# Time-warping distance in four skewed column blocks on 16 partitions, and the weights of later stages loaded early

## The diff under test

Each row of costs is cut in 4 blocks of 128 columns; lane `4k + b` holds block `k` of sequence `b`. In step `i` lane `4k + b` does row `i - k`, so there are 35 steps, and a shuffle across partitions passes the last cell of each block to its right neighbour. Distances and costs move in 16 smaller DMAs each, over two issue queues; the shifted costs are made by a shuffle of VectorE in place of DMAs; the table of next entries is moved in halves. Weights get tiles that live longer, and the loads of eleven stages are issued in the norm ahead of time warping (some expert weights in later norms). The zero fill of `nparts` moves from the softmax stage to the projection.

```diff
+class Early:
+    def load(self, dst, src):
+        self.moves.append((dst, src))
+        self.total += 16
+    def issue(self, queue):
+        for dst, src in self.moves:
+            queue.dma_start(dst, src).then_inc(self.loaded, 16)
...
 def norm_stage(...):
         @block.sync
         def _(sp):
+            for group in early:
+                group.issue(sp)
...
 def dtw_stage(nc, K, early):
-        drow = s.sb("distance_rows", [NB, CTX, SEQ])
-        R = s.sb("costs", [NB, CTX + 1, W])
+        drow = s.sb("distance_rows", [LANES, STEPS, BLOCK])
+        R = s.sb("costs", [SHUFFLED, STEPS + 1, BLOCK + 1])
...
+        def to_lane(queue, k, b):
+            queue.dma_start(drow[k * NB + b:k * NB + b + 1, k:k + CTX, :].rearrange("o i j -> o (i j)"),
+                            dist[b * CTX:(b + 1) * CTX, k * BLOCK:(k + 1) * BLOCK]).then_inc(moved, 16)
+        def from_lane(queue, k, b):
+            queue.dma_start(own[b * CTX:(b + 1) * CTX, 1 + k * BLOCK:1 + (k + 1) * BLOCK],
+                            R[k * NB + b:k * NB + b + 1, k + 1:k + 1 + CTX, 1:]).then_inc(back, 16)
...
-            row(0, 0.0)
-            with ve.Fori(1, CTX) as i:
-                row(i, BIG)
-            ve.wait_ge(back, 32 * NB)
+            for i in range(STEPS):
+                ve.wait_ge(rows, i)
+                ve.tensor_tensor(m[:], R[0:LANES, i, 1:], R[0:LANES, i, 0:BLOCK], ALU.min).then_inc(mins, 1)
+                ve.stream_shuffle(R[:, i + 1, 0:1], R[:, i, BLOCK:BLOCK + 1], from_left).then_inc(passed, 1)
+                ve.wait_ge(mins, i + 2)
+                ve.wait_ge(passed, i + 1)
+                ve.tensor_tensor_scan(R[0:LANES, i + 1, 1:], m[:], drow[:, i, :], R[0:LANES, i + 1, 0:1] if i else left0[:],
+                                      ALU.min, ALU.add).then_inc(rows, 1)
+            ve.wait_ge(back, 16 * NB * BLOCKS)
+            ve.stream_shuffle(above[:, 1:], own[:, 1:], from_above).then_inc(passed, 1)
...
 def decoder(nc, A, out):
+        norm_stage(nc, K, "norm_ssm", X, XT, early=[E[n] for n in names])
+        dtw_stage(nc, K, E["dtw"])
...
+                norm_stage(nc, K, "norm_moe0", s.sb("h", [P, TILES, P]), XT, affine=E["norm_moe0"], early=[first])
...
+            norm_stage(nc, K, "norm_attn1", X, XT, early=[many])
```

More of the change, by code:

```diff
@@ L53, in block, with __init__, tile @@
         return self.ctx.enter_context(self.nc.Block())
+class Early:
+    def __init__(self, nc, layer, name):
+        self.layer, self.name, self.moves = layer, name, []
+        self.loaded, self.total = nc.alloc_semaphore(f"early_{name}"), 0
+    def tile(self, name, shape, dt=F32):
+        return self.layer.sb(f"{self.name}_{name}", shape, dt)
+    def load(self, dst, src):
[4 more added lines that the diff above has]
+            queue.dma_start(dst, src).then_inc(self.loaded, 16)
 def bc(ap, axis, n):
@@ L74, in norm_stage @@
         shift = s.sb("shift", [P, TILES])
-        gb = s.sb("affine", [P, 2])
-        counted, gathered, root, inverted, shifted, normed_v, normed_a, turned, stored, loaded = (s.sem(n) for n in (
-            "counted", "gathered", "root", "inverted", "shifted", "normed_vector", "normed_scalar", "turned", "stored", "loaded"))
+        counted, gathered, root, inverted, shifted, normed_v, normed_a, turned, stored = (s.sem(n) for n in (
+            "counted", "gathered", "root", "inverted", "shifted", "normed_vector", "normed_scalar", "turned", "stored"))
         halves = [(h, slice(h * HT, (h + 1) * HT)) for h in range(2)]
@@ L113, in _ @@
                 if affine is not None:
-                    ve.wait_ge(loaded, 32)
+                    gb = affine.gb
+                    ve.wait_ge(affine.loaded, affine.total)
                 for k in range(0, TILES // G, 2):
@@ L135, in _ @@
                 if affine is not None:
-                    ac.wait_ge(loaded, 32)
+                    gb = affine.gb
+                    ac.wait_ge(affine.loaded, affine.total)
                 for k in range(1, TILES // G, 2):
@@ L950, with dtw_stage @@
 BIG = 1e30
-def dtw_stage(nc, K, ctx_rows, ctx_t):
+def dtw_stage(nc, K, early):
     X, XT, ps, ones = K["X"], K["XT"], K["ps"], K["ones"]
     W = SEQ + 1
+    BLOCKS = 4
+    BLOCK = SEQ // BLOCKS
+    LANES, SHUFFLED = BLOCKS * NB, 32
+    STEPS = CTX + BLOCKS - 1
+    from_left = [i + LANES if i < NB else i - NB if i < LANES else i for i in range(SHUFFLED)]
+    from_above = [CTX - 1] + list(range(CTX - 1))
     with Stage(nc, "dtw") as s:
-        ctx = s.sb("ctx", [P, P])
-        ctxT = s.sb("ctx_t", [P, P])
+        ctx, ctxT = early.ctx, early.ctxT
         xsq = s.sb("x_squares", [P, TILES * P])
@@ L982, in dtw_stage @@
         path = s.sb("path", [P, SEQ])
-        loaded, iotas, squared, ab, dist_sq, rooted, moved, mins, rows, back, vec, moved2, looked, moved3, spread = (
-            s.sem(n) for n in ("loaded", "iotas", "squared", "products", "dist_sq", "rooted", "moved", "mins", "rows",
-                               "back", "vec", "moved2", "looked", "moved3", "spread"))
+        iotas, squared, ab, dist_sq, rooted, moved, mins, rows, back, vec, zeroed, framed, marked, passed, looked, moved3, spread = (
+            s.sem(n) for n in ("iotas", "squared", "products", "dist_sq", "rooted", "moved", "mins", "rows",
+                               "back", "vec", "zeroed", "framed", "marked", "passed", "looked", "moved3", "spread"))
@@ L988, in _ @@
         @block.sync
         def _(sp):
-            sp.dma_start(ctx[:], ctx_rows).then_inc(loaded, 16)
-            sp.dma_start(ctxT[:], ctx_t).then_inc(loaded, 16)
             sp.wait_ge(rooted, 1)
[L993 to L999, removed]
@@ L1000, in _ @@
-            sp.wait_ge(vec, 8)
-            for b in range(NB):
-                sp.dma_start(erow[b:b + 1].rearrange("o i j -> o (i j)"), enter[b * CTX:(b + 1) * CTX, :]).then_inc(moved2, 16)
+            sp.wait_ge(zeroed, 1)
+            for k in range(BLOCKS):
+                for b in range(0, NB, 2):
+                    to_lane(sp, k, b)
+            sp.wait_ge(framed, 1)
+            for k in range(BLOCKS):
+                sp.wait_ge(rows, k + CTX)
+                for b in range(0, NB, 2):
+                    from_lane(sp, k, b)
@@ L1003, in _ @@
+            sp.wait_ge(vec, 8)
+            for h in range(1, -1, -1):
+                for b in range(NB):
+                    lo = b * CTX + h * CTX // 2
+                    sp.dma_start(erow[b:b + 1, h * CTX // 2:(h + 1) * CTX // 2, :].rearrange("o i j -> o (i j)"),
+                                 enter[lo:lo + CTX // 2, :]).then_inc(moved2[h], 16)
             sp.wait_ge(looked, CTX)
@@ L1032, in _ @@
             ac.activation(xsq[:], XT[:], ACT.Square).then_inc(squared, 1)
-            ac.wait_ge(loaded, 32)
+            ac.wait_ge(early.loaded, early.total)
             ac.activation(csq[:], ctx[:], ACT.Square, accum_out=aa[:]).then_inc(squared, 1)
@@ L1036, in _ @@
             ac.activation(dist[:], dist[:], ACT.Sqrt).then_inc(rooted, 1)
+            ac.wait_ge(rooted, 1)
+            ac.wait_ge(zeroed, 1)
+            for k in range(BLOCKS):
+                for b in range(1, NB, 2):
+                    to_lane(ac, k, b)
+            ac.wait_ge(framed, 1)
+            for k in range(BLOCKS):
+                ac.wait_ge(rows, k + CTX)
+                for b in range(1, NB, 2):
+                    from_lane(ac, k, b)
         @block.vector
         def _(ve):
-            ve.wait_ge(loaded, 32)
+            ve.wait_ge(early.loaded, early.total)
             ve.tensor_scalar(ctxT[:], ctxT[:], -2.0, None, ALU.mult).then_inc(squared, 1)
             ve.memset(R[:, 0, :], BIG).then_inc(vec, 1)
-            ve.memset(R[:, 1:, 0:1], BIG).then_inc(vec, 1)
+            ve.memset(R[:, 1:, BLOCK:BLOCK + 1], BIG).then_inc(vec, 1)
+            ve.memset(own[:, 0:1], BIG).then_inc(framed, 1)
+            ve.memset(above[:, 0:1], BIG).then_inc(mins, 1)
             ve.wait_ge(vec, 2)
@@ L1149, in part @@
             return parts[:, t2, j, :, i, :]
[L1151 to L1162, removed]
         @block.tensor
@@ L1166, in _ @@
             pe.sem_inc(turned, CR)
-            pe.wait_ge(loaded, 16 * n_loads)
+            pe.wait_ge(early.loaded, early.total)
             if shared:
@@ L1534, in _, with out_weights, out_project_stage @@
                         copy_out(it - 1)
-def out_project_stage(nc, K, name, src, w_dram, b_dram):
+def out_weights(early, w_dram, b_dram=None):
+    early.w, early.b = early.tile("w", [P, P]), None
+    early.load(early.w[:], w_dram)
+    if b_dram is not None:
+        early.b = early.tile("b", [P, P])
+        early.load(early.b[:], b_dram.partition_broadcast(P))
+def out_project_stage(nc, K, name, src, early):
     X, ps, ident = K["X"], K["ps"], K["ident"]
@@ L1541, in out_project_stage @@
     with Stage(nc, name) as s:
-        w = s.sb("w", [P, P])
-        b = s.sb("b", [P, P])
+        w, b = early.w, early.b
         rec = s.sb("reciprocals", [P, TILES, AH])
```

(98 more changed lines are left out.)

226 lines of the change are left out of this document (114 added, 112 removed).

## The computation

```python
def _dtw_cost(D):
    row0 = jnp.cumsum(D[0])
    def row_step(prev_row, d_row):
        first = d_row[0] + prev_row[0]
        def col_step(left, inp):
            d_ij, up, diag = inp
            r = d_ij + jnp.minimum(jnp.minimum(up, left), diag)
            return (r, r)
        _, rest = lax.scan(col_step, first, (d_row[1:], prev_row[1:], prev_row[:-1]))
        ...
def _align_one(small, large):
    D = _pairwise_euclidean(small, large)
    R = _dtw_cost(D)
    i_idx, j_idx, valid = _backtrack(R, T_small, T_large)
    contrib = small[i_idx] * valid[:, None].astype(small.dtype)
    return jnp.zeros((T_large, d), dtype=small.dtype).at[j_idx].add(contrib)
...
x = _layernorm(x + _L0_attn_ref(x, ...), axis=-1)          # state-space layer
x = _layernorm(x + _L0_xattn_ref(ctx_1024, x), axis=-1)    # time warping
x = _layernorm(x + _L0_ffn_ref(x, ...), axis=-1)           # attention and 8 experts, top 2
x = _layernorm(x + _L1_attn_ref(x, ...), axis=-1)          # attention
x = _layernorm(x + _L1_xattn_ref(ctx_1024, ctx_1024, x, ...), axis=-1)  # cross attention
x = _layernorm(x + _L1_ffn_ref(x, ...), axis=-1)           # 64 experts, top 8
```

## Where the time went without the edit

| What | Value |
|---|---|
| time, median of 3 runs | 1841.18 us (1840.08 to 1849.19) |
| profiled execution: time, span, granted clock | 1845.0 us, 1843.2 us, 0.864 |
| TensorE, VectorE, ScalarE busy | 1327.6, 1107.6, 922.3 us |
| first row of costs begins / last one begins | 538.59 / 611.25 us |
| idle VectorE before the first lookup (line 1082) | 10.3 us, ended by a DMA |
| idle TensorE ended by a weight DMA, other late stages | lines 1724, 1628, 1939, 1176, 1563: 4.5, 4.3, 4.2, 4.0, 3.9 us |
| idle TensorE at line 1366, both attention stages | 6.5 us, ended by a memset of GpSimd |
| duration of one DMA issue on SyncE's queue, around 696 us | 0.35 and 0.43 us |

### One profiled run, no edit

How to read it: one execution, slowest core, us unless ns; L and a number is a source line. 1 busy time by engine, 2 the same in 40 slices (tenths; PEclk the granted TensorE clock), 3 DMA queues, 4 the chain that set the end, 5 groups by cost and what they waited for, 6 DMA issues and landing times. The chain is left out here.

```text
span 1843.2 us, 28292 instructions
## 1 busy us (share of the span) xinstructions
PE 1327.6 (72%) x9558; PEld 794.7 (43%) x9558; DVE 1107.6 (60%) x2156; ACT 922.3 (50%) x1528; POOL 362.2 (20%) x527
## 2 busy tenths in 40 slices
PE   2699999999910004588865999994588885619997
PEld 2365666666600003444534666663322223513443
DVE  2598989999658378867743111118888873332334
ACT  1487878888510004666641444434577773313333
POOL 3276767767500002100000000003100000000000
PEclk9799999999965556899985999997799996658998
DMA  4222212112000400000000000000000000020000
GB/s 140 57 72 59 68 53 68 67 55 71 18 9 0 17 1 6 1 2 2 2 3 24 12 23 11 23 0 2 1 1 1 1 1 12 2 65 2 0 0 23
DMA packets 39664, 44.93 MB, mean 24 GB/s; under 512 B 8712, under 2 KB 35184, under 8 KB 39120
## 3 DMA queue, kind: packets, MB, share of 16 engines
q1 hardware_dynamic: 37824, 43.09, 8.9%
q10 hardware_dynamic: 1728, 0.36, 0.1%
HBM read 40.68 MB, written 1.70 MB: 23 GB/s over the span
## 5 line engine op out<-in xcount | busy, mean ns | idle before, releaser
L1510 ACT ACTIVATE softmax_probs<-bank 128x512 f32<-128x512 f32 (+1 forms) x448 | 231.8, 570 | 128.2 <-PE bank L1417 68.5
L1474 DVE TENSOR_REDUCE softmax_neg_max<-bank 128x2 f32<-128x1024 f32 (+1 forms) x192 | 218.6, 1175 | 59.6 <-PE bank L1373 34.2
L1797 DVE SCALAR_TENSOR_TENSOR X<-bank,experts_gates,X 128x128 f32<-128x128 f32 x128 | 36.1, 344 | 200.2 <-PE bank L1749 200.2
L1778 ACT ACTIVATE moe_hidden<-bank,moe_b_expert 128x512 f32<-128x512 f32 x128 | 87.9, 687 | 135.0 <-PE bank L1741 135.0
L822 DVE SCALAR_TENSOR_TENSOR units_convolved<-bank,ssm_taps,units_convolved 128x509 f32<-128x509 f32 x192 | 143.1, 745 | 13.9 <-ACT units_convolved L732 8.9
L1244 POOL MEMSET attn_v<- 128x8192 f32 x2 | 13.8, 6924 | 669.1 <-POOLq L28 483.7
L1405 PE MATMUL bank<-attn_q_split,attn_k_split 64*128 64x512 bf16 (+3 forms) x512 | 102.6, 348 | 49.5 <-ACT softmax_probs L1510 25.9
L1741 PE MATMUL bank<-XT,moe_w 128*128 128x512 f32 x256 | 124.2, 621 | 1.7 <-DVE X L1790 1.7
L1431 PE MATMUL bank<-softmax_probs,attn_v 128*32 128x512 f32 (+3 forms) x1024 | 118.8, 536 | 6.6 <-ACT softmax_probs L1510 6.5
L1749 PEld LDWEIGHTS bank<-moe_w,moe_hidden 128*128 128x128 f32 x1024 | 118.1, 192 | 11.5 <-issue 11.5
L912 POOL TENSOR_TENSOR units_c_decayed<-units_c_decayed,units_b_c_t 128x768 f32<-128x768 f32 x64 | 116.6, 1822 | 20.8 <-ACT units_b_c_t L745 20.8
(11 more groups left out here) (362 smaller groups left out, 2915.5 us busy)
## 6 DMA issues: line engine op xcount, KB each, us to landing
units_c_decayed<-scratch_cum_decay SPq DMA_DIRECT2D x64, 384.0 KB, 3.6
moe_w<-in_ffn_w_dram SPq DMA_DIRECT2D x16, 256.0 KB, 3.0
ssm_w_conv<-in_ssm_winT_dram SPq DMA_DIRECT2D x1, 1152.0 KB, 9.2
ssm_x_t<-in_ssm_xT_dram SPq DMA_DIRECT2D x4, 256.0 KB, 5.2
ssm_w_gate<-in_ssm_winT_dram SPq DMA_DIRECT2D x1, 1024.0 KB, 11.4
moe_w<-in_ffn_w_dram SPq DMA_DIRECT2D x1, 1024.0 KB, 4.8
out_dram<-X SPq DMA_DIRECT2D x4, 256.0 KB, 2.4
ssm_seg_stationary<-scratch_cum_parts SPq DMA_DIRECT2D x48, 8.0 KB
```

The costliest lines, as they stand in the source:

```text
L1474: ve.tensor_reduce(dst[:, :, two[0]], src, AX, ALU.max, negate=True).then_inc(s1_read, 1)
L1510: ac.activation(pt[:, kt % 2, i, two[0]:two[-1] + 1, q0:], ps[S2[n % RING_S]][:, 0:len(two) * w].rearrange("p (j q) -> p j q", q=w), ACT.E ...
L1778: ac.activation(hid[:, b % 2, f, :], ps[n % 2][:], ACT.Gelu, bias=b1e[:, par, f:f + 1]).then_inc(h_out, 1)
```

## Forecast, written ahead of the run

Stages run one after another with engines meeting between them, so shortening a stage shortens the whole. Time warping's 54 us and the weights' 37, less 5 for issues, give 86 us less: 1755 us, between 1730 and 1785.

## Timing with the edit

New time over old: 0.954, so faster.

The changed kernel takes 1757.87 us (median of 4 runs, 1756.3 to 1760.83) against 1841.28 us of the kernel before, measured beside it: 0.954 of it, 95% interval 0.9511 to 0.957, so 83 us less. The profiled execution has a span of 1755.6 us (before: 1843.2) and a mean granted clock of 0.886 (0.864).

What follows compares the result with a forecast made beforehand.

Steps and rivals of the forecast that it cites:

- time warping -54: Time-warping stage: shorter steps, smaller data moves and a context loaded early together give back about 54 us.
- early weights -37: Stages waiting for weights or the softmax fill: loading and filling earlier gives back 37 of 49 us of TensorE waits.
- +5 for the row of DMA issues: Norm ahead of time warping: some 32 early issues of about 0.4 us on SyncE, 13 us, lose about 5 us.
- The steps: Time warping's cost recurrence: 35 steps of about 1.25 us, 44 us, replace 32 rows taking 74 us: 30 us less.
- with the gaps: Inside each new time-warping step: idle time between VectorE operations, about 0.43 us per row in the kernel before, was included.
- The moves: Time-warping DMAs: waits before the traceback fall by about 14 us, before the first row 5, before the lookups 4.
- Loading the context early: Start of time warping: context already loaded, counted within the stage's gain of about 54 us, with no separate size.
- some 49 us of waits: TensorE waits: 14.1 us in last experts, 7.1 in cross attention, 21 in smaller waits, 6.5 for the softmax fill.
- the fill of the values: Projections: work beside some weight waits, given as an example of why only 37 of 49 us were counted.
- The way to a slower kernel: TensorE clock: three more 46 us slices fall from 9 to 5 tenths, time near 1866 us; chance of slower 0.02.

## Looking back

### Why the prediction was right

The forecast was 86 us less, 1755 us, from three terms: time warping -54, early weights -37, and +5 for the row of DMA issues. The measured time is 1757.87 us against 1841.28, 83 us less. The cause is both halves of the change, nearly independent of each other: with the new time warping alone the kernel took 1784.92 us (57 us less), and with the early weights alone 1816.11 us (26 us less). The two mechanisms are the forecast ones; the sizes came out 3 us better for time warping and 6 us worse for the weights with their issues (26 against 37 less 5), so part of the miss cancels in the sum.

**Time warping: right in sum, by errors that cancel.** Against the -54 us forecast for the stage itself, the trace shows about -56: the stretch fell by 49.9 us although the issues ahead of it cost it some 6, and with the new time warping alone it fell by 55.8.
- The steps were forecast at 1.25 us each, 44 us in all and 30 less than the 74 of the 32 rows. They took 0.97 us, from 545.28 to 579.07 us, 33.8 in all: 40 less. The term that was mis-sized is "with the gaps": I carried the 0.43 us of gaps in a row over to the new step, where under 0.1 us is left. They belonged mostly to the loop over rows, which the change also writes out. Unrolling those rows alone, still 512 columns on 4 partitions, cut the row from 2.32 to 1.96 us and the stage by 10.9 us. So of the 40 us about 11 come from dropping the loop, and about 29 from the narrow blocks. The shuffle filled no gap: with the shuffle put ahead of the minimum, a step took 0.88 us. The minimum was priced rightly (279 ns for 0.28 us), the scan a little low (472 ns for 0.41 us).
- The moves were forecast at -14, -5 and -4 us. The one before the traceback gave 15.1 us (21.3 to 5.5 and a shuffle of 0.7). Half the bytes were left to move, issuing them took 5.6 and 5.5 us on two queues at once where it took 13.0 on one (612.50 to 625.54 us), and the issues began at 576.27 us, 2.8 us before the last scan ended, since the first blocks of columns were done by then; no run separates these three. The one before the first row gave 0.7 us (12.1 to 11.4), the one before the lookups 1.8 (10.3 to 8.5). What failed is the idea that smaller DMAs arrive sooner: before the first row the four issues of the kernel before took SyncE 2.54 us, and the eight on each of the two queues took 5.05 and 5.37 us. That the issue time ate the gain fits these numbers but was not tested alone.
- Loading the context early gave nothing: from the first work in the stage to the distances it took 6.3 us before (519.43 to 525.73) and 7.8 after (525.36 to 533.14). The scaling of the context then ran beside GpSimd's zero fill and took 3865 ns in place of 227; with that fill held back the distances came 1.7 us earlier, after 6.1 us.

**The row of issues: right, a little low.** SyncE's 32 early issues ran from 509.28 to 524.93 us, while the norm's own last work ended at 519.0 us. The cost was forecast at 5 us; time warping began 16.03 us after the norm ahead of it where it had begun after 9.86, so it was 6.2. With 18 of the issues moved to the next norm, the wait ahead of the scaling of the context fell from 6.9 to 0.6 us and the stretch by 5.9.

**The weights: about 31 us, and 37 in one trace by luck.** Forecast were 37 of some 49 us of waits. Line by line, these waits went from 48.6 to 17.9 us, 30.7 less, because each of them gave way to a next one: a signal of another engine, or the meeting between two blocks. That is the term that was mis-sized; of what would end the waits next the forecast named only the fill of the values. The stretches behind time warping did fall by 37.4 us: 15.8 around the last experts (where a wait of 14.1 us became 2.5), 8.2 in cross attention, 6.0 each in the layer-0 experts and layer-1 attention, and only 1.4 in layer-0 attention, where ScalarE still waits for GpSimd's fill of the values (17.4 us in both projections, 16.8 before). But not all of that is the weights. TensorE was busy 9.7 us less there with the same matmuls, and the kernel before was profiled in an execution 3.7 us above its median. With the same early weights but the old time warping these stretches fell by 30.4 us, with TensorE's busy time as before within 2 us; in three runs of the changed kernel with one detail altered (the shuffle's place, the zero fill held back, 18 issues moved; the last two on another chip) they fell by 32.2, 32.9 and 25.6 us. Taking out what TensorE's busy time changed by, all five kernels with early weights gained 26 to 29 us there. So the 37.4 is the largest of five, and what lies above some 30 goes with the granted clock, not with the weights.

**The way to a slower kernel did not come.** The forecast's rival was three more slices of the trace at 5 tenths of the clock. The slices at 6 tenths or less went from nine to seven, and the mean granted clock rose from 0.864 to 0.886. About half of that rise only says that time warping, where the clock is 0.52 before and after, became shorter: with the new time warping alone the mean was 0.875, with the clocks behind it as before within 0.01.

### What to carry to other kernels

In a chain of short dependent operations, ask how much of each gap belongs to the loop before you price a narrower step; here unrolling alone would have given a quarter of the gain (10.9 of 40 us). Count the issues when a transfer is split or a batch of loads is hoisted: here one queue took about half a microsecond for each (15.65 us for 32), and the block, which ends with a meeting of the engines, ended with the last of them. A hoisted load is worth the wait that it ended, less the wait that ends next in its place: 48.6 us of waits became 17.9 here.

### What the runs showed that I had not expected

- VectorE's scaling of a 128 x 128 tile took 3865 ns beside GpSimd's fill of 3.82 us (525.34 to 529.16 us), and ended with it; with the fill held back it took 227 ns again. The Trainium skill, page "SBUF — State Buffer", section "Who interferes with whom", says that VectorE in a mode that uses two ports and GpSimd exclude each other for whole instructions. The two runs here agree with it for a fill, at a cost of 1.7 us on the chain; in which mode the scaling ran, no trace here shows.
- Cross attention with its norm took 36.0 us in the changed kernel and 43.2 us in the run with 18 of the early issues moved behind time warping, with the same weights in place and the same 0.93 us of wait, at granted clocks of 0.76 and 0.64. This stage can so lose as much by the clock as the removed wait of 7.1 us gave it; what decides it here stays open. Single runs that differ by less than this say little, so the stretches are compared one by one.
